# Gathers of the nearest rows held back by TensorE's count of units, with one unit and one remainder moved at the end of the search

## What was changed

The constants and lists are worked out when the kernel is built. Four things change. GpSimd waits before the gathers of tile `t` (from tile 2 on) until `used` has reached `search_end + int(3.3 t) - 3`, at most the number of all units. `NEAR_US`, which spaces the places where ScalarE and VectorE take up the tiles, is 5.6 in place of 5.2. The one unit that stood behind the scores of tile 30 stands behind those of tile 31. VectorE's remainder of block `m - 1` (`last_rest`, L1187) stands behind the last scan of places, where it stood before it.

```diff
-LAST_US, NEAR_US, NEAR_FIRST = 1.7, 5.2, 8.0
+LAST_US, NEAR_US, NEAR_FIRST = 1.7, 5.6, 8.0
+
+UNITS_A_TILE, UNITS_AHEAD = 3.3, 3
...
         for c in range(28):
             v = self.last_visit(c % 2, ended[c // 2], False)
-            self.beside.setdefault(min(8 + c // 3 * 4 + c % 3, NT - 1), []).append(v)
+            at = 8 + c // 3 * 4 + c % 3
+            self.beside.setdefault(at if at < NT - 2 else NT - 1, []).append(v)
...
             scan_places(NT - 2)
-            last_rest(m - 1)
             new_degrees(m)
             scan_places(NT - 1)
             new_inverse(m)
+            last_rest(m - 1)
             last_rest(m)
...
                 if t >= GSLOTS:
                     pool.wait_ge(weighted, t - GSLOTS + 1)
+                if t >= 2:
+                    pool.wait_ge(used, min(PLAN.search_end + int(UNITS_A_TILE * t) - UNITS_AHEAD, len(PLAN.visits)))
                 for r in range(TOPK):
                     pool.indirect_dma_start(
```

## The computation

```python
def _lap_mul(A, x):
    d = 1.0 / jnp.sqrt(jnp.sum(A, axis=-1))
    return d[:, None] * (A @ (d[:, None] * x))
z = leaky_relu(_lap_mul(A, x) @ W1 + b1, negative_slope=0.1)
sq = jnp.sum(z * z, axis=-1)
d2 = jnp.maximum(sq[:, None] + sq[None, :] - 2.0 * (z @ z.T), 0.0)
S = jnp.exp(-jnp.sqrt(d2 + 1e-10) / 2.0)
S = jnp.where(ranks_of(-S) < 4, S, 0.0)      # the 4 nearest of each row
out = _lap_mul(S + A, x) @ W2 + b2
```

## The kernel as it stood

| what | value |
|---|---|
| time, median of 3 | 1382.62 us (1382.04 to 1384.88) |
| profiled execution: time | 1383.85 us |
| profiled execution: span | 1382.0 us |
| PE (TensorE) busy | 1330.5 us, 96% |
| DVE (VectorE) busy | 1079.1 us, 78% |
| ACT (ScalarE) busy | 712.7 us, 52% |
| POOL (GpSimd) busy | 138.1 us, 10% |
| granted TensorE clock, mean | 0.993 |
| gathers L1274, 128 of them | 127.6 us, 997 ns each |

### One profiled run, no edit

One profiled execution on the slowest core, in us unless ns is written; L12 is line 12 of the kernel. 1 busy time (PEld: TensorE's weight loads), 2 busy tenths in 40 slices (PEclk: granted clock), 3 DMA queues, 4 the chain that ended last, 5 costly groups with the idle time before them and its releaser, 6 DMA issues.

```text
span 1382.0 us, 15176 instructions
## 1 busy us (share of the span) xinstructions
PE 1330.5 (96%) x5366; PEld 948.1 (69%) x5366; DVE 1079.1 (78%) x1494; ACT 712.7 (52%) x1084; POOL 138.1 (10%) x146
## 2 busy tenths in 40 slices
PE   7999999999899999999999899997999999999997
PEld 4556677778778876777877778776777777544443
DVE  7987888988999788766655898679999999623333
ACT  2322223446666677765555678556655566332333
POOL 0000000000000000000000100000000000077775
PEclk9999999999999999999999999999999999999999
DMA  9777665557876595556555889900111111699996
GB/s 348 236 255 244 224 208 205 185 185 248 303 257 223 206 343 165 186 216 221 172 196 181 304 279 336 346 1 8 54 54 46 48 44 54 224 336 357 357 355 226
DMA packets 82859, 291.46 MB, mean 211 GB/s; under 512 B 10849, under 2 KB 10977, under 8 KB 82785
## 3 DMA queue, kind: packets, MB, share of 16 engines
q1 hardware_dynamic: 78048, 280.01, 57.5%
q0 software_dynamic: 4736, 10.49, 2.4%
HBM read 286.27 MB, written 4.19 MB: 210 GB/s over the span
## 4 chain that ended last, share of the span: by engine, by line
PE 65%; DVE 28%; issue 3%; ACT 2%; DMA 1%; POOL 1%; SPq 0%; ACTq 0%; POOLq 0%
PE ps L449 19%; PE ps L444 12%; PE ps L446 12%; PE ps L445 12%; DVE best_at L1158 9%; DVE rows_T L1154 9%; DVE A_lo L1082 5%; PE ps L519 1%; PE ps L547 1%; PE ps L482 1%; PE ps L548 1%; PE ps L488 1%; DVE hn L938 1%; PE ps L506 1%; PE ps L553 1%
## 5 line engine op out<-in xcount | busy, mean ns | idle before, releaser
L1082 DVE TENSOR_TENSOR A_lo<-ring,A_hi 128x1024 fp32r<-128x1024 f32 x335 | 398.6, 1220 | 62.3 <-ACT A_hi L659 59.8
L659 ACT ACTIVATE A_hi<-ring 128x1024 fp32r<-128x1024 f32 x335 | 345.6, 1056 | 103.8 <-PE ps L446 93.8
L444 PE MATMUL ps<-A_hi,G_odd_hi 128*128 128x512 f32 x534 | 217.5, 407 | 2.5 <-DVE A_lo L1082 2.5
L446 PE MATMUL ps<-A_hi,G_odd_lo 128*128 128x512 f32 x534 | 209.2, 392 | 0.0
L445 PE MATMUL ps<-A_lo,G_odd_hi 128*128 128x512 f32 x534 | 208.5, 391 | 0.0
L449 PE MATMUL ps<-ring,G_last 128*128 128x512 f32 x468 | 205.9, 592 | 0.0
L659 ACT ACTIVATE scores<-ps,neg_sq 128x1024 f32<-128x1024 f32 x128 | 137.6, 1111 | 52.8 <-PE ps L620 33.3
L449 PEld LDWEIGHTS ps<-ring,G_last 128*128 128x128 f32 x468 | 88.3, 190 | 99.0 <-issue 97.1
L444 PE MATMUL ps<-A_hi,G_even_hi 128*128 128x512 f32 x368 | 153.7, 418 | 0.2 <-DVE A_lo L1082 0.2
L1154 DVE MAX8 rows_T<-scores 128x8 f32<-128x4096 f32 x32 | 141.3, 4415 | 9.0 <-ACT scores L659 9.0
L446 PE MATMUL ps<-A_hi,G_even_lo 128*128 128x512 f32 x368 | 143.7, 390 | 0.0
(11 more groups left out here) (134 smaller groups left out, 1506.2 us busy)
## 6 DMA issues: line engine op xcount, KB each, us to landing
ring<-adj_t SPq DMA_DIRECT2D x524, 512.0 KB, 4.7
X<-x_rows SPq DMA_DIRECT2D x8, 256.0 KB, 7.4
scaled_rows<-G_last POOLq DMA_DIRECT2D x8, 256.0 KB, 2.7
landing<-scaled_rows,best_at POOLq DMA_INDIRECT x128, 5.3
out_rows<-X SPq DMA_DIRECT2D x8, 256.0 KB, 5.1
pack<-packed SPq DMA_DIRECT2D x1, 836.0 KB, 14.4
pack<-packed SPq DMA_DIRECT2D x1, 192.0 KB, 3.8
```

The lines of the kernel that those rows point to most:

```text
L444: mm(acc, G_hi[odd][:, kb, t, :], hi, start=start, stop=False)
L446: done = mm(acc, G_lo[odd][:, kb, t, :], hi, start=False, stop=stop)
L659: return nc.scalar.activation(out_ap, in_ap, func, **k)
L1082: v_.tensor_tensor(A_lo[:, s, :, :], ring[:, s, :, :], A_hi[:, slot_of(v), :, :].bitcast(fp32), ALU.subtract).then_inc(lower_ready, 1)
```

## Timing with the edit

Change in run time: +1.0%.

The changed kernel took 1397.95 us (median of 7, 1396.88 to 1399.4) beside 1384.02 us for the kernel before on the same chips: ratio 1.0104, 95% interval 1.0092 to 1.0115, so it is slower by about 14 us. The profiled span grew from 1382.0 to 1396.2 us.

The account below looks back on a forecast made before the run. Behind the search, TensorE's 94 units and GpSimd's gathers were taken as two bounds that end together. Later gathers add 11.4 us, TensorE's wait gives back 1.1: 1382.6 + 10.3 = 1392.9 us, predicted as 1393.0, range 1390.5 to 1395.5 us.

Parts of the forecast that it names:

- Slower, by the gathers that start behind TensorE's last units: At the end of the kernel, late gathers add 11.4 us on the path that sets the end; chance of slower 0.96.
- The unchanged tail behind the last gather: Behind the last gather, scaling, adding, the last block's rows and its store follow as before, 8.6 us to the end.
- TensorE gets 1.1 us back: At a split unit that ScalarE reached late behind the first gathers, TensorE's wait of 1.1 us can go.
- The last gather is issued 11.6 us behind TensorE's end: Tile 29's gathers, then eight of tiles 30 and 31 at 1.25 us each, end 11.6 us behind TensorE, before 0.2 us.
- The new wait asks for more units than there are: Behind the search, tiles 30 and 31 ask for 96 and 99 units, capped at 94, all of TensorE's work.
- The rival, that freed bandwidth lets TensorE finish 10 us sooner: Ring loads beside fewer gathers let TensorE finish some 10 us sooner, giving 1382 us; held improbable, chance of faster 0.02.

## Afterwards

### Why the kernel became slower, and what of the prediction held

The main cause: GpSimd has no time to spare behind the search, and the change makes it wait there. GpSimd issues 128 gathers one behind the other, from 1207.1 to 1373.4 us in the kernel before (1.30 us each), and TensorE ends its 94 units at 1373.2 us; the two end together. Held for TensorE's count, the gathers start their last one 14.3 us later (1386.71 against 1372.45 us), TensorE ends 0.8 us later only, and the span grows by 14.2 us. With the hold taken out and all else of the change kept, the kernel took 1384.9 us beside 1383.37 us, ratio 1.0005 (0.9995 to 1.0015); with it, the ratio is 1.0104. A tile's hold is paced at 3.3 units, 5.7 us, where its four gathers take 5.0 to 5.2 us, so GpSimd is let go too late and can't catch up. Tile 27's gathers start at 1361.41 us, where they started at 1348.02 us before: 13.4 of the 14.3 us are there by then.

Point by point:

- **Slower, by the gathers that start behind TensorE's last units: held.** I forecast 1393.0 us against 1382.6 us before, by a sum of 10.3 us; measured were 1397.95 us, 13.9 us more between medians and 14.2 us between spans. The forecast was too small and its range, up to 1395.5 us, did not hold the time. Of the 5.0 us between forecast and time, 1.4 us are the kernel before, which took 1384.02 us beside the changed one; the rest is the sum's. Between spans the sum is 3.9 us short, and two of its terms, below, make that up.
- **The unchanged tail behind the last gather: held.** From the last gather's start to the end of the span it was 9.6 us before and 9.5 us after, and 9.6 to 9.7 us in the four variants whose holds were thinned or opened sooner.
- **"TensorE gets 1.1 us back": failed, 1.9 us of the miss.** I had taken its wait at a split unit as gone, since the first gathers start sooner (by 3.2 us, where I had said some 4). That wait did go: at the next split unit TensorE was 1.1 us ahead of the kernel before. But I had let the holds cost TensorE nothing. The held gathers kept ScalarE, and VectorE behind it, waiting, so that TensorE waited at two other split units, 1.09 and 0.31 us, and fell back by 1.9 us. With the hold taken out it had no such gap and ended at 1372.6 us, 0.6 us sooner than before. With it, TensorE ended at 1374.06 us.
- **"The last gather is issued 11.6 us behind TensorE's end": mis-sized, 2.0 us of the miss.** It was 13.6 us (1387.65 against 1374.06 us). I had let tile 29's wait, two units ahead of the end, be the last that binds, and its gathers and the later ones take 1.25 us each, and the waits ahead of it cost nothing. The wait that binds last is tile 27's, eight units ahead: from 1361.41 us on the gathers stood in one row and took 1.33 us a step, so tile 29 began 1.5 us ahead of TensorE's end and not 3.4. With only tile 27 held, one wait of 16.0 us, the kernel took 1395.16 us beside 1384.63 us, 10.5 us more.
- **"The new wait asks for more units than there are": true of the code, but hardly what costs.** Freeing tiles 28 to 31 of their waits gave 1396.46 us beside 1397.95 us, with overlapping intervals (1.0077 to 1.0111 and 1.0092 to 1.0115 of the kernel before). In the trace of the changed kernel tile 30 didn't wait for TensorE at all. With all holds opened five units sooner none asks for more units than there are, and the kernel still took 1388.76 us beside 1383.37 us: 5.4 us more in place of 13.9, and the difference of 8.5 us is that of five units, 8.6 us.
- **The holds of the tiles ahead, put at nothing: they count.** My sum had no term for them. Holds of tiles 2 to 15 alone cost 6.8 us (1391.44 beside 1384.63 us), and of the 10.3 us by which GpSimd was late at tile 15, against the kernel without a hold, 9.4 us were left at the last gather.
- **The rival, that freed bandwidth lets TensorE finish 10 us sooner: fell.** TensorE had nearly no gaps to give back: in no variant did its last unit end more than 2.3 us sooner than before (1370.94 us, with all holds five units sooner).

The other edits. The unit and the remainder moved at the search's end bring the first gather 3.2 us forward, and without the hold TensorE's gap of 1.1 us is gone with it. Against that the spacing of 5.6 leaves ScalarE four tiles behind TensorE's last unit in place of two, and it ends them 1.7 us later (1377.9 against 1376.2 us). Neither was run by itself; together they make no measurable difference. But beside the hold these edits are needed: the hold alone, in the kernel before with its spacing of 5.2, took 1444.84 us, 61 us more. That it is the spacing that counts is read from that trace; the spacing was not changed by itself beside the hold. ScalarE then takes up a tile ahead of a split unit before its held gathers are there, TensorE waits for the split unit (36.3 us in nine gaps), and its count opens the next hold later. The Trainium skill, "PSUM — Partial Sum Buffer", section "Engine vs sequencer instructions", says that ScalarE's queue is strictly first in, first out; that trace agrees: the split unit's upper part, 1.04 us of work, started at 1387.92 us, right behind two tiles for whose gathers ScalarE had waited 11.18 and 3.18 us.

### What to carry to other kernels

Before an engine is held back to even out its traffic, add up what it has still to issue and compare that with the time that is left: here 128 gathers at 1.30 us were as long as the 94 units beside them, and waits early, late or at one tile alone all came back for the most part at the end. The hold that sets the end is the last one that binds, and its cost is the remaining issues minus the remaining units, here 20 gathers at 1.33 us less 8 units at 1.72 us, 12.8 us, so look for it several tiles ahead of the end. And a wait on a consumer's count closes a ring if that consumer, by way of an in-order engine, waits for what is held.

### What the runs showed of the hardware that I had not expected

- Gathers of 128 rows of 512 B are issued 1.25 us apart as a rule (0.94 us busy and 0.30 us between), but some take 1.4 to 1.9 us busy, nearly all of them while the ring's loads run, which lifts the mean step to 1.30 us (the kernel before). I had priced all at 1.25. What makes single ones long stays open.
- With TensorE done and the loads over, the last gather landed 2.40 us after its issue (after) and 2.44 to 2.57 us in the variants with a hold, against a median of 5.2 us over the stage. The Trainium skill, "DMA: Bandwidth & Descriptors", section "Anatomy of one DMA — SWDGE (gpsimd) path", fits 2.0 us plus bytes over 436 GB/s; an estimate by it for 64 KB is 2.15 us, and the quiet measurements lie 0.25 to 0.4 us above it.
- The hold alone cost 61 us, more than TensorE's gaps of 36.3 us at split units in it. TensorE's granted clock also fell to 0.50, its lower level of 1.2 GHz, for the 4.7 us behind a gap of 7.57 us, and over 1370 to 1420 us it was 0.81 on average; TensorE's last unit ended 48.4 us later than before, and the last gather started 11.0 us behind it.
